# Router logits by token: x as the stationary operand, 16 router columns moved

## What was changed

The operands of the router's matmuls change places. For each k-tile and each of the eight 128-token blocks, `act_hi` and then `act_lo` (128 x 128) are stationary, and the 16 columns of `wr2` are moved: 64 matmuls of 16 columns in place of 16 of 512. The result of block b is by token and accumulates in columns 16b to 16b+15 of bank 2. None of them has a start flag; the bank gets its zeros from the warm-up matmuls, which now write to bank 2. The two copies of logits, the eight transposes and three semaphores go, and VectorE reads the logits as soon as the last router matmul is done.

```diff
-            act.wait_ge(s_log, 1)
-            act.activation(log_T[:, 0:HALF], ps[0:2 * E, 2, :], ACT.Copy).then_inc(s_logT, 1)
...
             dve.wait_ge(s_log, 1)
-            dve.tensor_copy(log_T[:, HALF:T], ps[0:2 * E, 3, :]).then_inc(s_logD, 1)
-            dve.wait_ge(s_logP, 1)
...
             for _ in range(8):
-                pe.matmul(ps[:, 0, :], warm[:, 0:P], warm, start=True, stop=True).then_inc(s_tick, 1)
+                pe.matmul(ps[:, 2, :], warm[:, 0:P], warm, start=True, stop=True).then_inc(s_tick, 1)
             pe.wait_ge(s_x[0], 16)
-            pe.matmul(ps[:, 0, :], warm[:, 0:P], warm, start=True, stop=True)
+            pe.matmul(ps[:, 2, :], warm[:, 0:P], warm, start=True, stop=True)
...
             def router(k, hfs):
-                for hf in hfs:
-                    th = slice(HALF * hf, HALF * hf + HALF)
-                    pe.matmul(ps[0:2 * E, 2 + hf, :], wr2[:, k, :], act_hi[:, k, th], start=(k == 0), stop=False)
-                    ins = pe.matmul(ps[0:2 * E, 2 + hf, :], wr2[:, k, :], act_lo[:, k, th], start=False, stop=(k == KD - 1))
+                for b in range(hfs[0] * NBATCH // NH, (hfs[-1] + 1) * NBATCH // NH):
+                    t, c = slice(SEQ * b, SEQ * b + SEQ), slice(2 * E * b, 2 * E * b + 2 * E)
+                    pe.matmul(ps[:, 2, c], act_hi[:, k, t], wr2[:, k, :], start=False, stop=False, skip_group_check=True)
+                    ins = pe.matmul(ps[:, 2, c], act_lo[:, k, t], wr2[:, k, :], start=False, stop=(k == KD - 1 and b == NBATCH - 1), skip_group_check=True)
                 return ins
...
             base(0, 0, range(2, 3))
-            pe.wait_ge(s_cst, 16)
-            for b in range(NBATCH):
-                if b % (NBATCH // 2) == 0:
-                    pe.wait_ge(s_logD if b else s_logT, 1)
-                ins = pe.transpose(ps[:, 2, 2 * E * b:2 * E * b + 2 * E], log_T[:, P * b:P * b + P], ident[0:2 * E, 0:2 * E])
-            ins.then_inc(s_logP, 1)
             base(0, 0, range(3, KD))
             base(1, 4, range(1, KD))
             pe.wait_ge(s_wlo0, KD + 1)
             pe.wait_ge(s_hAc, 1)
             base(2, 6, range(2))
+            pe.wait_ge(s_cst, 16)
             pe.wait_ge(s_gex, 1)
```

More of the change, by code:

```diff
@@ L232, in build @@
         ident = cst[:, C_ID:C_ID + P]
-        log_T = res[0:2 * E, KD - 1, :]
         ZERO_PARTS = ((0, 2), (2, 5), (5, FT0))
@@ L273, in build @@
         s_wrhi, s_wrlo = sem("s_wrhi"), sem("s_wrlo")
-        s_log, s_logT, s_logP, s_gate_c, s_exp, s_gex, s_gTp, s_hAc, s_logD = (
-            sem(n) for n in ("s_log", "s_logT", "s_logP", "s_gate_c", "s_exp", "s_gex", "s_gTp", "s_hAc", "s_logD"))
+        s_log, s_gate_c, s_exp, s_gex, s_gTp, s_hAc = (
+            sem(n) for n in ("s_log", "s_gate_c", "s_exp", "s_gex", "s_gTp", "s_hAc"))
         s_hA, s_hg, s_hghi, s_hglo = (sem(n) for n in ("s_hA", "s_hg", "s_hghi", "s_hglo"))
```

## What the kernel has to compute

```python
base = jnp.einsum('btd,od->bto', x, W)
logits = jnp.einsum('btd,ed->bte', x, Wr)          # E = 8 experts
logits = logits + bias[:, None, :]                 # one_hot(language id) * 5.0
topw, topi = jax.lax.top_k(logits, 2)
weights = jax.nn.softmax(topw, axis=-1)
gates = jnp.sum(one_hot(topi, E) * weights[..., None], axis=-2)
h = jnp.einsum('btd,erd->bter', x, A)
return base + 2.0 * jnp.einsum('bter,bte,eor->bto', h, gates, B)
```

## The kernel as it stood

| | before |
|---|---|
| time, median of 3 runs | 444.74 us (444.53 to 444.99) |
| the profiled execution: its time, its span | 445.29 us, 443.5 us |
| PE (TensorE matmul) busy | 439.6 us (99%), 1954 matmuls |
| PEld (TensorE weight load) busy | 358.9 us (81%) |
| DVE (VectorE), ACT (ScalarE), POOL (GpSimd) busy | 345.6, 218.2, 192.8 us |
| chain that ended last | PE 99% |
| what PE waited for, all together | 1.2 us, before its first matmul |
| granted TensorE clock | full in all 40 slices |

### One profiled run, no edit

How to read it: one execution, slowest core, us unless ns; L and a number is a source line. 1 busy time by engine, 2 the same in 40 slices (tenths; PEclk the granted TensorE clock), 3 DMA queues, 4 the chain that set the end, 5 groups by cost and what they waited for, 6 DMA issues and landing times.

```text
span 443.5 us, 5522 instructions
## 1 busy us (share of the span) xinstructions
PE 439.6 (99%) x1954; PEld 358.9 (81%) x1954; DVE 345.6 (78%) x446; ACT 218.2 (49%) x285; POOL 192.8 (43%) x162
## 2 busy tenths in 40 slices
PE   8999999999999999999999999999999999999997
PEld 4688888888888888888888888888888888888886
DVE  3778999898876988949787668768688578999922
ACT  4514575665542212528577656456466554474200
POOL 0356888987007200900005869897997400000000
PEclk9999999999999999999999999999999999999999
DMA  8955112210007686287369617937568146885623
GB/s 272 227 165 175 52 49 80 86 48 0 2 1 254 205 314 256 82 303 304 119 238 327 241 47 225 338 125 267 182 210 273 60 144 262 342 292 182 217 105 142
DMA packets 30456, 79.98 MB, mean 180 GB/s; under 512 B 2384, under 2 KB 15840, under 8 KB 28768
## 3 DMA queue, kind: packets, MB, share of 16 engines
q1 hardware_dynamic: 26752, 68.24, 44.4%
q0 software_dynamic: 3104, 10.73, 8.0%
q10 hardware_dynamic: 576, 0.72, 0.5%
HBM read 58.95 MB, written 20.72 MB: 180 GB/s over the span
## 4 chain that ended last, share of the span: by engine, by line
PE 99%; DVE 0%; issue 0%; DVEq 0%
PE ps L1670 10%; PE ps L1930 10%; PE ps L1932 10%; PE ps L1931 10%; PE ps L1671 10%; PE ps L1674 10%; PE ps L2045 5%; PE ps L2044 5%; PE ps L1790 5%; PE ps L1792 5%; PE ps L1791 5%; PE ps L2043 5%; PE ps L1913 2%; PE ps L1911 2%; PE ps L1912 2%; PE ps L1681 1%
## 5 line engine op out<-in xcount | busy, mean ns | idle before, releaser
L1670 PE MATMUL ps<-h_hi,ring_hi 128*128 128x512 f32 x152 | 59.4, 391 | 0.0
L1671 PE MATMUL ps<-h_lo,ring_hi 128*128 128x512 f32 x152 | 59.2, 389 | 0.0
L1110 DVE TENSOR_TENSOR ring_lo<-raw,ring_hi 128x1792 fp32r<-128x1792 f32 (+3 forms) x24 | 47.1, 1966 | 11.1 <-ACT ring_hi L746 11.0
L1930 PE MATMUL ps<-zt_hi,ring_hi 128*128 128x512 f32 x140 | 54.6, 390 | 0.0
L1932 PE MATMUL ps<-zt_hi,ring_lo 128*128 128x512 f32 x140 | 54.5, 389 | 0.0
L1931 PE MATMUL ps<-zt_lo,ring_hi 128*128 128x512 f32 x140 | 54.5, 389 | 0.0
L746 ACT ACTIVATE ring_hi<-raw 128x1792 fp32r<-128x1792 f32 (+1 forms) x23 | 36.6, 1593 | 23.5 <-PE ps L1932 10.1
L1674 PE MATMUL ps<-h_hi,ring_lo 128*128 128x512 f32 x152 | 47.8, 389 | 0.0
L636 POOL DMA_INDIRECT scale<-in_sc_gu,idx_gu x20 | 27.6, 1380 | 23.6 <-DVE idx_dn L1147 16.6
L1670 PEld LDWEIGHTS ps<-h_hi,ring_hi 128*128 128x128 f32 x152 | 28.5, 188 | 6.7 <-issue 0.5
L1674 PEld LDWEIGHTS ps<-h_hi,ring_lo 128*128 128x128 f32 x152 | 28.5, 188 | 6.0
(11 more groups left out here) (252 smaller groups left out, 1111.1 us busy)
## 6 DMA issues: line engine op xcount, KB each, us to landing
ad_raw<-in_w1T SPq DMA_DIRECT2D x8, 1024.0 KB, 5.9
wd<-down_weights SPq DMA_DIRECT2D x7, 1024.0 KB, 5.6
down_weights<-dhi SPq DMA_DIRECT2D x7, 896.0 KB, 4.6
down_weights<-dlo SPq DMA_DIRECT2D x7, 896.0 KB, 4.0
raw<-in_gu SPq DMA_DIRECT2D x12, 512.0 KB, 3.6
wd<-down_weights SPq DMA_DIRECT2D x7, 768.0 KB, 5.6
draw<-in_d SPq DMA_DIRECT2D x7, 512.0 KB, 4.3
dn_work<-in_qw_dn SPq DMA_DIRECT2D x11, 256.0 KB
```

The source lines that it names most:

```text
L1110: dve.tensor_tensor(dst, src, hi_part.bitcast(F32), ALU.subtract).then_inc(done_sem, 1)
L1670: pe.matmul(ps[:, bank + hf, :], w_hi, v_hi[:, t], start=first, stop=False)
L1671: pe.matmul(ps[:, bank + hf, :], w_hi, v_lo[:, t], start=False, stop=False)
L1930: pe.matmul(ps[:, bank, :], ring1_hi[s][:, w], z_hi[:, t], start=first and k == 0, stop=False, skip_group_check=True)
```

## On the chip

Change in run time: +0.9%.

| | before | after |
|---|---|---|
| time, median of 8 runs | 444.76 us (444.34 to 445.02) | 447.63 us (447.23 to 451.31) |
| ratio after to before | | 1.009, 95% interval [1.006, 1.012] |
| the profiled execution: its time, its span | 445.29 us, 443.5 us | 451.31 us, 449.5 us |
| PE matmuls | 1954 | 1994 |
| granted TensorE clock, mean of the profiled execution | 1.0 | 0.992 |

The eight times after fall into two groups: five from 447.23 to 447.86 us with a mean clock of 0.999 or 1.0, and three from 450.57 to 451.31 us with 0.992. The profiled execution is one of the three. The median of 447.63 us is the mean of the fourth and fifth in order (447.40 and 447.86 us); the five at full clock alone have a median of 447.25 us, 2.5 us above the kernel before. The ratio of 1.009 is that of the means and holds the three long ones.

A forecast was written before the change was run, and what follows sets the result against it. TensorE was taken to bound the kernel: 7.0 us of narrow matmuls plus 0.3 of returns minus 4.4 removed gave +2.9 us, so 447.5 us, range 445.6 to 449.0; slower by over 0.2% had 0.86.

The forecast's parts named there:

- TensorE is the bound, so its stream decides: Whole kernel: TensorE's waits are 99% of the span, so what its instruction stream gains or loses should arrive whole.
- The main cause: each of the 64 narrow matmuls costs its weight load: Router: loads of 128 fp32r columns set the pace of 64 16-column matmuls, 110 ns each, 7.0 us.
- Seven returns from narrow to wide matmuls at 0.05 us: Returns from router to wide matmuls: a load lies open at each, some 0.05 us, 0.3 us together.
- The removed work, 3.7 us of router and 0.7 us of transposes: Router's 16 old matmuls 3.7 us, eight transposes 0.59 us, restart about 0.1 us: 4.4 us saved; PSUM copies worth nothing.
- The strongest case against, a pace of 74 ns: Router loads issued as densely as the transposes': 4.7 us replace 4.4, waits swallow the rest, 444.7 us; within 0.2% 0.10.

## Review

### Why the prediction was right, and what it left out

The kernel took 447.6 us against 444.8 us before, forecast was 447.5 us. The direction, the reason and the size of the main term held; some terms of the sum were off, and one effect was not foreseen at all. That the two medians match to 0.1 us is in part luck: at full clock the changed kernel took 447.25 us, 2.5 us more than before where 2.9 us were forecast, and the long executions raised its median.

**TensorE is the bound, so its stream decides.** Held, almost to the end. Between the first router matmul and the first matmul of the FFN TensorE needed 2.4 us more at full clock (34.41 us before, 36.79 us after), and the medians of such executions are 2.5 us apart (447.2 to 444.7 us). The prediction said that all of it arrives at the end; some 0.25 us did not, since the kernel before had two short waits for data in this stretch (0.16 us for `act_hi`, 0.09 us at the FFN's start) that the changed kernel, being later, does not have.

**The main cause: each of the 64 narrow matmuls costs its weight load.** The prediction argued that a load of 128 fp32r columns hides behind nothing when only 16 columns are moved, and took 110 ns for each. Measured: 111 ns. The rows that it named only bounded the pace, from 74 ns (the distance of the old transposes) to 120 or 126 ns, and nothing in them picks out 110, so a hit within 1 ns is luck; the argument is borne out. With 64 columns moved by each the distance stayed at 111 ns; with only 64 columns loaded, which leaves out the logits of half of the tokens, it fell to 58 ns and the kernel took 444.7 us, as before the change. Sixteen matmuls of 512 columns, 0.23 us apart, 3.7 us in all, became 64 loads, and all that the change costs at full clock goes away with half of the columns loaded. The Trainium skill, "TensorE: Matmul & The Clock Gate", section "LDWEIGHTS (loading the stationary operand)", gives P/1.2 ns for the load of P columns, whatever the contraction. By that, 107 ns for 128 columns and 53 ns for 64 are an estimate of the load. The traces come close for fp32r (111 and 58 ns a matmul, 0.83 ns for each column more) and differ for the plain fp32 transposes of the kernel before, which also load 128 columns and were 74 ns apart; there the measurement decides.

**Seven returns from narrow to wide matmuls at 0.05 us.** Mis-sized: each costs 0.08 us (0.31 us to the next start instead of 0.23), 0.6 us in all. But the first narrow load of each group hides behind the wide matmul ahead of it, so the 64 matmuls, one group of sixteen and six of eight, take 6.6 us (1.70 + 6 x 0.81), not 7.0. The two errors nearly cancel.

**The removed work, 3.7 us of router and 0.7 us of transposes.** The router was right. The transposes were a little short: taken out of the kernel before, together with the two copies, they gave 1.1 us (0.7 to 1.5), of which the timeline shows 0.8 at the transposes. Whether the two copies have a part in the rest is not shown. With the terms as the timelines show them, 6.6 + 0.6 - 3.7 - 0.8 = +2.7 us, for the +2.9 us of the prediction; less the 0.25 us of waits that went away, this is the measured +2.4 us.

**The strongest case against, a pace of 74 ns.** It did not come. The prediction called the eight transposes, 74 ns apart, the same shape in plain fp32, and noted that their loads are recorded at 136 ns and the fp32r loads at 188 to 191 ns, 52 ns more. Of these 52 ns, 37 came back in the pace (111 instead of 74 ns). The shape was not quite the same, as those loads have 16 rows instead of 128. But that is not the reason: the gates' transposes of the kernel before load 128 rows by 128 columns of plain fp32 and are recorded as short, here in busy us and mean ns.

```profile
L1749 PEld LDWEIGHTS ps<-cst,raw 128*128 128x128 f32 x8 | 0.9, 141 | 0.1
```

Whether plain fp32 or the transpose makes these loads shorter, no run separates.

**What no step of the prediction had: the clock.** In four of twelve executions of the changed kernel the granted clock of TensorE fell to half, 1.2 of 2.4 GHz, in the profiled one for some 6.6 us amid the router's groups (0.50 from 15 to 20 us), and these executions took 450.6 to 451.3 us, 3.5 us more; 20 executions of the kernel before beside the experiments had a mean clock of 1.0. TensorE did not stand idle ahead of the fall (busy 5.00 of 5.00 us from 5 to 10 and from 10 to 15 us), and it had 24 of the narrow matmuls behind it. With 48 of them in one row of 5 us the fall came in four of four executions, 450 us and more in three of them, and in the profiled one it had moved to 21.8 us, into that row; so the narrow matmuls bring it, not the start of the kernel. With 64 columns moved in place of 16 the row still had it in four of four. With the groups spread out and 64 columns moved, and with them spread out and 64 columns loaded, none of four had it each, too few to tell from one in three. Why the spread-out groups have it in some executions only, and what about such a row lowers the clock, stays open.

### What to carry to other kernels

Which operand is stationary is a question of loads, not of multiplications: here 16 moved columns behind 128 loaded ones cost 111 ns a pair, so the 64 pairs, with the returns to wide matmuls, cost as much as some 30 matmuls of 512 columns, and leaving out eight transposes and two copies gave back only 1.1 us. Where the narrow side is 16 wide, keep it stationary and let the long side stream, if TensorE is the bound; the transposed result is cheap to turn. If matmuls whose pace the loads set can't be avoided, look at the granted clock of several executions, and don't gather them in one row: in one row of 48 they took the kernel from 447.2 to 451.7 us here.

### What the runs showed of the hardware

- With a new stationary fp32r operand for each matmul and few columns moved, a matmul takes 111 ns for 128 columns loaded and 58 ns for 64, so 0.83 ns for each column more. Whether 16 or 64 columns are moved behind the 128 makes no difference. At half clock the same pair takes 0.21 us, so this pace goes with the granted clock.
- The loads of plain fp32 transposes with as many columns are shorter: 136 to 141 ns recorded instead of 188 to 191, and eight transposes with 16 moved columns 74 ns apart.
- TensorE's clock can fall while the engine is always busy. By the mean clocks it did in 4 of 12 executions with groups of 8 to 16 narrow matmuls between wide ones, in 0 of 4 where these moved 64 columns, and in 8 of 8 with 48 in a row. In the three profiled falls it came back to full some 7 us later, with wide matmuls running.
